# Attention over a graph plus a mixture-of-experts layer: scores made key by query, with a running elementwise maximum and the values product 16 units behind

**Trace summary.** How to read it: one execution, slowest core, us unless ns; L and a number is a source line. 1 busy time by engine, 2 the same in 40 slices (tenths; PEclk the granted TensorE clock), 3 DMA queues, 4 the chain that set the end, 5 groups by cost and what they waited for, 6 DMA issues and landing times.

```text
span 792.7 us, 16848 instructions
## 1 busy us (share of the span) xinstructions
PE 775.1 (98%) x5676; PEld 724.1 (91%) x5676; DVE 505.1 (64%) x1579; ACT 400.0 (50%) x655; POOL 49.4 (6%) x122
## 2 busy tenths in 40 slices
PE   5999999999999999999999999999999799999998
PEld 4889999999999999999999999999998799999998
DVE  5855666666666666666666667666666776544444
ACT  5865434545554445455543545555444466544543
POOL 6500000000000000000000000000000410000000
PEclk9999999999999999999999999999999999999999
DMA  8000000000000000000000000000001100000000
GB/s 265 2 23 22 23 23 23 0 21 21 21 21 21 21 13 8 21 21 21 21 21 21 16 5 21 21 21 21 21 0 54 54 14 16 27 26 13 26 26 26
DMA packets 14342, 21.27 MB, mean 27 GB/s; under 512 B 2160, under 2 KB 10736, under 8 KB 14320
## 3 DMA queue, kind: packets, MB, share of 16 engines
q1 hardware_dynamic: 13504, 20.39, 8.2%
q10 hardware_dynamic: 816, 0.59, 0.2%
HBM read 17.57 MB, written 3.41 MB: 26 GB/s over the span
## 4 chain that ended last, share of the span: by engine, by line
PE 94%; DVE 3%; ACT 1%; issue 1%; DMA 1%; POOL 0%; SPq 0%; DVEq 0%; ACTq 0%
PE score_ps L410 12%; PE score_ps L412 11%; PE score_ps L411 11%; PE attn_ps L509 10%; PE attn_ps L511 10%; PE attn_ps L510 10%; PE turn_ps L495 9%; PE attn_ps L410 3%; PE attn_ps L411 3%; PE attn_ps L412 3%; PE turn_ps L411 1%; PE turn_ps L412 1%; PE turn_ps L410 1%; PE q_ps L410 1%; PE q_ps L411 1%; PE q_ps L412 1%
## 5 line engine op out<-in xcount | busy, mean ns | idle before, releaser
L659 ACT ACTIVATE probsT_hi<-turn_ps 128x512 fp32r<-128x512 f32 (+1 forms) x182 | 103.1, 566 | 272.7 <-PE turn_ps L495 272.7
L509 PE MATMUL attn_ps<-v_hi,probsT_hi 128*128 128x258 f32 x676 | 204.7, 303 | 4.4 <-DVE probsT_lo L842 4.4
L510 PE MATMUL attn_ps<-v_lo,probsT_hi 128*128 128x256 f32 x676 | 190.8, 282 | 0.0
L511 PE MATMUL attn_ps<-v_hi,probsT_lo 128*128 128x258 f32 x676 | 190.7, 282 | 0.0
L887 DVE CUSTOM_DVE_ANT_0 probs<-score_ps,no_edge 128x512 f32<-128x512 f32 (+1 forms) x182 | 118.5, 652 | 105.2 <-PE score_ps L412 92.1
L842 DVE TENSOR_TENSOR probsT_lo<-turn_ps,probsT_hi 128x512 fp32r<-128x512 f32 (+1 forms) x182 | 118.8, 653 | 64.9 <-ACT probsT_hi L659 63.7
L410 PE MATMUL score_ps<-xnT_hi,qT_hi 128*128 128x512 f32 (+1 forms) x364 | 140.4, 386 | 0.9 <-DVE chunk_max L887 0.7
L412 PE MATMUL score_ps<-xnT_hi,qT_lo 128*128 128x512 f32 (+1 forms) x364 | 137.5, 378 | 0.0
L411 PE MATMUL score_ps<-xnT_lo,qT_hi 128*128 128x512 f32 (+1 forms) x364 | 136.2, 374 | 0.0
L509 PEld LDWEIGHTS attn_ps<-v_hi,probsT_hi 128*128 128x128 f32 x676 | 127.7, 189 | 5.6 <-DVE probsT_lo L842 5.6
L510 PEld LDWEIGHTS attn_ps<-v_lo,probsT_hi 128*128 128x128 f32 x676 | 128.6, 190 | 0.0
(11 more groups left out here) (154 smaller groups left out, 1232.9 us busy)
## 6 DMA issues: line engine op xcount, KB each, us to landing
edges_sb<-in_edges SPq DMA_DIRECT2D x25, 416.0 KB, 3.1
tokens<-in_x SPq DMA_DIRECT2D x6, 512.0 KB, 9.2
out<-tokens SPq DMA_DIRECT2D x12, 256.0 KB, 2.1
no_edge<-in_w2T SPq DMA_DIRECT2D x1, 1024.0 KB, 5.6
probs<-in_w1T SPq DMA_DIRECT2D x1, 1024.0 KB, 5.3
probs<-in_edges SPq DMA_DIRECT2D x1, 416.0 KB, 9.0
tokens<-in_x SPq DMA_DIRECT2D x1, 256.0 KB, 3.6
probs<-in_wq ACTq DMA_DIRECT2D x1, 256.0 KB, 4.0
```

The lines of the kernel that those rows point to most:

```text
L509: pe.matmul(attn_ps[t][:, 0:VW], hi, v, start=(key_tile == 0), stop=False)
L510: pe.matmul(attn_ps[t][:, 0:D], hi, v_lo[:, key_tile * VW:key_tile * VW + D], start=False, stop=False)
L511: mm = pe.matmul(attn_ps[t][:, 0:VW], lo, v, start=False, stop=end)
L659: return a.activation(dst, src, ACT.Copy)
```

**Starting point.**

| | us or share |
|---|---|
| measured, median of 3 | 794.4 us |
| the profiled execution, span of the page | 792.7 us |
| PE busy | 775.1 us (98%) |
| DVE busy | 505.1 us (64%) |
| ACT busy | 400.0 us (50%) |
| POOL busy | 49.4 us (6%) |
| steps of the attention loop, 67.5 to 610 us: PE / DVE / ACT / POOL busy | 541.7 / 363.2 / 261.3 / 13.2 us of 542.5 |
| change-over to the feed-forward part, 610 to 640 us: PE busy | 25.6 of 30 us |
| feed-forward part, 640 to 792 us: PE busy | 149.4 of 152 us |
| first stage, 0 to 45 us: PE / DVE / ACT busy | 36.2 / 31.3 / 32.8 us |
| transposes of the probabilities (L495) | 676 of 128x128 |
| fp32r products of 512 columns in the scores (L410 to L412) | 1092, of which 936 full and 156 of 256 columns |
| granted TensorE clock | 1.00 throughout |

**Computes.**

```python
def gnn(n, adj, Wq, Wk, Wv):              # n = layernorm(x), x is 3327 x 256
    q, k, v = n @ Wq.T, n @ Wk.T, n @ Wv.T
    mask = adj.T                          # 0.5% of the entries are edges
    scores = where(mask, q @ k.T, -1e30)
    attn = where(mask, softmax(scores, axis=1), 0)
    return attn @ v

def ffn(t, router_w, w1, b1, w2, b2):     # t = layernorm(x), 64 experts, top 2, all with the same weights
    probs = softmax(t @ router_w.T)       # top-2 gates; an expert keeps its first 256 tokens
    y = gelu(t @ w1.T + b1) @ w2.T + b2   # hidden width 1024
    return y * (sum of the kept gates of the token)

x = x + gnn(layernorm(x), adj, Wq, Wk, Wv)
out = x + ffn(layernorm(x), ...)
```

**Change tried.** The scores now have keys on the partitions: one unit is 256 keys by 256 queries, laid out as 128 x 512, and a block of 256 queries has 13 units; there are 169 units in all. So the probabilities come out as the values product wants them and the transposes are gone; in exchange the maximum over keys runs across partitions. VectorE adds the mask into a slot of a ring of 17 slots, keeps an elementwise maximum over the block's units in PSUM, and after the last one TensorE turns that maximum (4 transposes), VectorE reduces it over keys, and TensorE spreads it over all partitions (2 transposes) into shift_ps. Then VectorE subtracts it from each unit, ScalarE takes the exponential twice (as the high half and in full), GpSimd makes the low half, and TensorE's values product follows 16 units behind the scores. ScalarE makes the mask of every unit. The router takes six tiles at once, every third block. The tokens leave the on-chip memory: x is loaded again for each block, and the sum and the turned, normalised tokens are stored to DRAM and loaded for the feed-forward part, which no longer normalises and turns them. All loops are written out. The core of the diff (the first stage works on two tiles at a time, which is left out, as are the feed-forward bodies and the rest of the router, which keep their operations):

```diff
-tokens = sb("tokens", [P, TILES * D], F32)
-probs = sb("probs", [P, 2, KEYS], F32)
+    UNITS = TILES // 2
+    BLOCKS = TILES // 2
+    ALL = BLOCKS * UNITS
+    W = 2 * B
+    LAG = 3
+    DEPTH = UNITS + LAG
+    SHIFT_AT = DEPTH - 2
+    RING = DEPTH + 1
+ring = sb("ring", [P, RING * W], F32)
+pT_hi = sb("pT_hi", [P, 3, W], F32R)
+pT_lo = sb("pT_lo", [P, 3, W], F32R)
...
+x1_out = nc.dram_tensor("x1_out", [BLOCKS, P, 2 * D], F32)
+xhatT_out = [nc.dram_tensor(f"xhatT_out{i}", [BLOCKS, P, KC * B], F32) for i in range(2)]
...
@@ SyncE
+    def store_x1(c):
+        sp.wait_ge(attn_taken, 2 * c + 2)
+        sp.dma_start(x1_out[c], x1[:, c % 2].rearrange("p t d -> p (t d)")).then_inc(x1_stored, 16)
+    def store_xhatT(c):
+        sp.wait_ge(router_split, c + 1)
+        for half, part in zip(xhatT_out, (rT_hi, rT_lo)):
+            sp.dma_start(half[c], part[:].bitcast(F32).rearrange("p k b -> p (k b)")).then_inc(xhatT_stored, 16)
+    def load_xhatT(b):
+        at = (b + 1) % 2
+        if b < 2:
+            sp.wait_ge(scores_ready, ALL - UNITS * (1 - b))
+        else:
+            sp.wait_ge(hidden_ready, FP * (b - 1))
+        sp.wait_ge(xhatT_stored, 32 * (b + 1))
+        for half, part in zip(xhatT_out, (qT_hi, qT_lo)):
+            sp.dma_start(part[:, at].bitcast(F32).rearrange("p k b -> p (k b)"), half[b]).then_inc(xhatT_in[at], 16)
...
@@ GpSimd
+    def first_mask(u):
+        pool.wait_ge(edges_in[0], 16)
+        at_least(pool, masked, u - 1)
+        g.tensor_scalar(no_edge[:, u % 2], edges_sb[:, u * W:(u + 1) * W], -NO_EDGE, NO_EDGE,
+                        ALU.mult, ALU.add).then_inc(first_masks, 1)
+    def probs_lo(h):
+        pool.wait_ge(exp_out, h + 1)
+        at_least(pool, values_done, h - 2)
+        g.tensor_tensor(pT_lo[:, h % 3], slot(h), pT_hi[:, h % 3], ALU.subtract).then_inc(probs_split, 1)
+    def step(s):
+        b, u = divmod(s, UNITS)
+        if 0 <= s - SHIFT_AT < ALL:
+            probs_lo(s - SHIFT_AT)
+        if u == 4 and b >= 2:
+            second_norm(b - 2)
+    for s in range(UNITS, ALL + UNITS):
+        step(s)
+    for p in range(FP):
+        pool.wait_ge(w2_hi_out, p + 1)
+        pair = slice(2 * p, 2 * p + 2)
+        g.tensor_tensor(w2T[1][:, pair], pair_slot[p], w2T[0][:, pair], ALU.subtract).then_inc(w2_split, 1)
+        pool.wait_ge(w1_hi_out, p + 1)
+        pair = slice(p * B, (p + 1) * B)
+        g.tensor_tensor(w1T[1][:, :, pair], w1nat[:, :, pair], w1T[0][:, :, pair], ALU.subtract) \
+            .then_inc(w1_split, 1)
+    for s in range(ALL + UNITS, ALL + SHIFT_AT):
+        step(s)
+    second_norm(BLOCKS - 1)
...
@@ TensorE
-    def turn_probs(m, t, g):
-        if g in (0, HEAD // CHUNK):
-            pe.wait_ge(exp_done, 2 * m + 1 + (g > 0))
-        at_least(pe, probs_split, CH * m + g - 1)
-        ps = turn_ps[(CH * t + g) % 2]
-        for j in range(width(g) // P):
-            at = g * CHUNK + j * P
-            mm = pe.transpose(ps[:, j * P:(j + 1) * P], probs[:, t, at:at + P], ident[:])
-        mm.then_inc(probs_turned, 1)
-    def values(m, t, g):
-        pe.wait_ge(probs_split, CH * m + g + 1)
-        if g == 0:
-            at_least(pe, attn_taken, m - 1)
-        s = (CH * t + g) % 2
-        last = width(g) // P - 1
-        for j in range(last + 1):
-            key_tile = g * (CHUNK // P) + j
-            hi, lo = probsT_hi[:, s, j * P:(j + 1) * P], probsT_lo[:, s, j * P:(j + 1) * P]
-            v = v_hi[:, key_tile * VW:(key_tile + 1) * VW]
-            end = g == CH - 1 and j == last
-            pe.matmul(attn_ps[t][:, 0:VW], hi, v, start=(key_tile == 0), stop=False)
-            pe.matmul(attn_ps[t][:, 0:D], hi, v_lo[:, key_tile * VW:key_tile * VW + D], start=False, stop=False)
-            mm = pe.matmul(attn_ps[t][:, 0:VW], lo, v, start=False, stop=end)
-        mm.then_inc(values_done, 1)
+    def scores(s):
+        b, u = divmod(s, UNITS)
+        if u == 0:
+            pe.wait_ge(q_split, b + 1)
+        at_least(pe, masked, s - 1)
+        for i in range(2):
+            keys = slice((2 * u + i) * P, (2 * u + i + 1) * P)
+            for k in range(KC):
+                mm = split_product(score_ps[s % 2][:, i * B:(i + 1) * B],
+                                   (xnT_hi[:, k, keys], xnT_lo[:, k, keys]),
+                                   (qT_hi[:, b % 2, k], qT_lo[:, b % 2, k]), k == 0, k == KC - 1)
+        mm.then_inc(scores_ready, 1)
+    def turn_max(b):
+        pe.wait_ge(block_max_ready, b + 1)
+        for t in range(2):
+            for i in range(2):
+                at = i * B + t * P
+                mm = pe.transpose(max_ps[:, (2 * t + i) * P:(2 * t + i + 1) * P], block_max[:, at:at + P], ident[:])
+        mm.then_inc(max_turned, 1)
+    def spread_max(b):
+        pe.wait_ge(max_cols_ready, b + 1)
+        at_least(pe, shifted, UNITS * b)
+        for t in range(2):
+            mm = pe.transpose(shift_ps[:, t * P:(t + 1) * P], max_cols[:, t], ident[:])
+        mm.then_inc(max_spread, 1)
+    def values(h):
+        c, u = divmod(h, UNITS)
+        pe.wait_ge(probs_split, h + 1)
+        for t in range(2):
+            if u == 0:
+                at_least(pe, attn_taken, 2 * c - 1 + t if c else 0)
+            for i in range(2):
+                m = 2 * u + i
+                at = i * B + t * P
+                hi, lo = pT_hi[:, h % 3, at:at + P], pT_lo[:, h % 3, at:at + P]
+                pe.matmul(attn_ps[t][:, 0:VW], hi, v_tiles[0][:, m], start=(m == 0), stop=False)
+                pe.matmul(attn_ps[t][:, 0:D], hi, v_tiles[1][:, m, 0:D], start=False, stop=False)
+                mm = pe.matmul(attn_ps[t][:, 0:VW], lo, v_tiles[0][:, m], start=False, stop=(m == TILES - 1))
+        mm.then_inc(values_done, 1)
+    def step(s):
+        b, u = divmod(s, UNITS)
+        if s < ALL:
+            scores(s)
+        if u == 0 and b <= BLOCKS:
+            turn_max(b - 1)
+        if u == 1 and b <= BLOCKS:
+            spread_max(b - 1)
+        if u == 5 and b + 1 < BLOCKS:
+            queries(b + 1)
+        if u == 7 and b >= 2:
+            turn_xhat(b - 2)
+        if u == 9 and b >= 2:
+            logits(b - 2)
+        if u == 11 and batch_in(b) is not None:
+            ranks(batch_in(b))
+        if s >= DEPTH:
+            values(s - DEPTH)
...
+    last = len(BATCHES) - 1
+    for b in range(BLOCKS):
+        hidden(b)
+        if b == 0:
+            turn_xhat(BLOCKS - 1)
+        if b == 1:
+            logits(BLOCKS - 1)
+        if b == 2:
+            ranks(last - 1)
+        if b == 5:
+            ranks(last)
+        if b < BLOCKS - 1:
+            output(b)
+        else:
+            last_output(b)
...
@@ ScalarE
-    def make_mask(n, t, half):
-        act.wait_ge(edges_in, 16 * n)
-        at_least(act, scores_taken, CH * (n - 1))
-        keys = slice(half * (KEYS // 2), (half + 1) * (KEYS // 2))
-        ins = a.activation(no_edge[:, t, keys], edges_sb[:, keys], ACT.Copy, bias=NO_EDGE, scale=-NO_EDGE)
-        if half:
-            ins.then_inc(mask_ready, 1)
-    def exps(m, t, parts=(0, 1)):
-        act.wait_ge(minus_max_ready, m + 1)
-        for i in parts:
-            part = probs[:, t, (0, HEAD)[i]:(HEAD, KEYS)[i]]
-            a.activation(part, part, ACT.Exp, bias=minus_max[:, t:t + 1]).then_inc(exp_done, 1)
-    def probs_hi(m, t, g):
-        act.wait_ge(probs_turned, CH * m + g + 1)
-        at_least(act, values_done, CH * m + g - 1)
-        s = (CH * t + g) % 2
-        copy(probsT_hi[:, s, 0:width(g)], turn_ps[s][:, 0:width(g)]).then_inc(probs_hi_out, 1)
+    def make_mask(s):
+        b, u = divmod(s, UNITS)
+        act.wait_ge(edges_in[b % 2], 16 * (b // 2 + 1))
+        act.wait_ge(masked, s - 1)
+        at = (b % 2) * TILES * B + u * W
+        a.activation(no_edge[:, s % 2], edges_sb[:, at:at + W], ACT.Copy, bias=NO_EDGE, scale=-NO_EDGE) \
+            .then_inc(masks, 1)
+    def exps(h):
+        act.wait_ge(shifted, h + 1)
+        at_least(act, values_done, h - 2)
+        a.activation(pT_hi[:, h % 3], slot(h), ACT.Exp).then_inc(exp_hi_out, 1)
+        a.activation(slot(h), slot(h), ACT.Exp).then_inc(exp_out, 1)
+    def step(s):
+        b, u = divmod(s, UNITS)
+        if s + 1 < ALL:
+            make_mask(s + 1)
+        if 0 <= s - SHIFT_AT < ALL:
+            exps(s - SHIFT_AT)
+        if u == 5 and b >= 2:
+            normalise(b - 2)
+        if u == 6 and b + 1 < BLOCKS:
+            queries_hi(b + 1)
+        if u == 8 and b >= 2:
+            router_hi(b - 2)
+        if u == 7 and batch_in(b) is not None:
+            router_exps(batch_in(b))
+    act.wait_ge(scores_ready, ALL)
+    for p in range(FP):
+        w2_hi(p)
+        w1_hi(p)
+    for s in range(ALL + UNITS, ALL + SHIFT_AT):
+        step(s)
+    router_exps(len(BATCHES) - 2)
+    normalise(BLOCKS - 1)
...
@@ VectorE
-    def take_scores(n, t, g):
-        if isinstance(n, int) and n < 2:
```

(238 more changed lines are left out.)

894 lines of the change are left out of this document (352 added, 542 removed).

**After the run.** The edit cost 0.68% of the run time.

The changed kernel takes 800.5 us (median of 5, 799.4 to 802.1) against 794.6 us: ratio 1.0068, 95% interval 1.005 to 1.0086. It is slower by 0.7%, where 757 us was forecast. Its profiled execution has a span of 800.3 us. The experiments are set against 794.5 us for the kernel before, the median of 13 runs.

The account below looks back on a forecast made before the run. TensorE was taken to bound the attention steps, busy 541.7 of 542.5 us. 794.4 - 65 - 7 + 20 + 9 + 4 = 755 us, rounded up to 757 us for small chains at block ends; range 738 to 784.

Parts of the forecast that it names:

- The work that leaves TensorE: Attention steps and feed-forward part: transposes go, transposes of maxima come, scores become 256-column products; net 65 us less work.
- 20 for stalls: Attention blocks, mainly with router batches: VectorE's dependent chain, stretched by GpSimd working in every unit, gives back 20 us.
- 9 at the change-over: End of attention: last low half waits behind eight weight halves on GpSimd, ScalarE normalises before its first gelu; 9 us.
- 4 in the first stage: First stage: VectorE gets one pass more, costing 4 us.
- 7 for gaps: Attention steps: short gaps at each turn of chunk, estimated at 0.3 us a step, should go; 7 us less.
- the feared mutual hold-up in each unit: Attention units: GpSimd and VectorE delay each other, one needing over 3.3 us a unit; 840 us; slower overall given 0.06.

Follow-up runs that it names:

- the kernel with both edits: The changed kernel with router instructions spread over the block and the feed-forward weights' low halves made by VectorE, not GpSimd: 765.3 us, ratio 0.964 to the kernel before.

**Why the prediction was wrong.**

The forecast was 757 us, faster by 37; the kernel became slower by 6 (800.5 against 794.6 us).

**The main cause.** In three of the twelve timed blocks of 256 queries, the ones with a router batch, VectorE runs six, three and four router instructions of 128x384 in a row, later six small ones and a chain of eight, in its one queue. Behind them stand the sum that empties the attention accumulator, the shift for which ScalarE and with it the router's input wait, and the maximum of the block, and TensorE waits in turn: 4.6, 4.6 and 2.2 us, where an ordinary block has one wait of 1.05 us. Twice in such a block its granted clock is 0.50, the lower of its two levels (1.2 GHz), for 3.4 or 6.8 us each time. So these blocks take 57.9, 56.8 and 56.7 us where the ordinary ones take 41.7: 46 us together. With the same router instructions put one to three at a time between the units, the blocks took 45.6 us (and mostly 42.6 us those behind) and the kernel 771.3 us. This alone turns a loss of 6 us into a gain of 23 us over the kernel before. It works in two ways, which the runs separate in part. Of the 15 to 16 us that a batch costs, 5 to 7 us go when GpSimd's pass is cut short, so that it no longer stretches the router's instructions; in rows they still cost 8 to 10 us. Spread out, with hardly any stretching either, they cost about 5 us.

**The work that leaves TensorE was right.** The forecast had 65 us of work less, with the transposes gone. Counting TensorE's instructions in both traces at their pace (0.229 us for 512 columns, about 0.12 for 256, 0.11 for a transpose) gives an estimate of 765 us of work before and 700 after: 65 us less. The rest of the spans is time in which TensorE didn't progress at full pace: about 28 us before, 100 us after. The forecast allowed 26 us more of it (20 for stalls, 9 at the change-over, 4 in the first stage, less 7 for gaps), and it is 72 us more. By stage, each figure good to 2 or 3 us:

| time not spent at full pace (estimate, us) | before | after |
|---|---|---|
| first stage, to 67 us | 11 | 14 |
| attention blocks, three with a batch | 7 for all | 49 |
| attention blocks, the others | | 15 |
| end of the attention part | 7 | 17 |
| feed-forward part | 3 | 6 |

**The step that failed: the 20 us allowed for the stalls of the batches.** The prediction saw that VectorE's dependent chain would add some 10 us of work to each of three blocks, on top of 34 us of 40 filled, and that GpSimd would stretch it, and allowed 20 us for all stalls. Measured, the three blocks alone are 46 us longer than ordinary ones. The work was not the trouble: an ordinary block fills 29.6 us of VectorE's 41.7, and the longest with a batch 44.0 of 57.9. The prediction compared amounts of work, and the price goes by position: a row of instructions delays whatever stands behind it in the queue, however idle the engine is elsewhere in the block. Six router instructions, 4.5 us, ahead of the sum that empties the accumulator made TensorE wait 4.6 us, where in ordinary blocks it doesn't wait for that sum at all; the chain of eight, 4.0 us, ahead of the block's maximum made it wait 2.2 us.

**GpSimd and VectorE: right in kind, a part in size.** Four router instructions of each batch, with both inputs in SBUF, took 1.62, 1.28, 1.29 and 1.52 us beside GpSimd's pass instead of 0.55. With GpSimd's pass cut to 64 of its 512 columns (the rest of the low half left at zero) they took 0.68 us or less, the batch blocks 50.1 to 51.7 us, and the kernel 778.2 us. So 5 to 7 of the 15 to 16 extra microseconds of a batch come from GpSimd, through longer rows and through the waits and half clock behind them. Ordinary blocks stayed at 41.7 us, so GpSimd's shorter pass did nothing else for them; whether it helped the batch blocks in another way, no run separates. The mask and the shift, each with one operand in PSUM, kept 0.68 to 0.69 us with GpSimd at work in every unit: the feared mutual hold-up in each unit, the way to 840 us, didn't happen. The Trainium skill, "SBUF — State Buffer", section "Who interferes with whom", says that a VectorE instruction with two SBUF inputs contends with a GpSimd instruction that reads SBUF, and one with at most one SBUF input outside the two-port modes doesn't. The trace agrees: 1.62 us for the comparison of two SBUF tiles and 0.68 us for the shift.

**The clock: its fall was not in the prediction at all.** The kernel before ran at clock 1.00 throughout, and the prediction priced waits by their own length. In the changed kernel TensorE had the half clock for 44 us in seven stretches, each beginning in or near a long wait of TensorE; about 35 us of it met a TensorE with work, which at half pace is 17 us lost. In a block with a batch it is 4.6 to 5.9 of the 15 to 16 us; the longer waits are the other 10. The Trainium skill, "TensorE: Matmul & The Clock Gate", section "What's actually happening", gives 1.2 GHz for an idle array and 2.4 GHz for a busy one and nothing between; the trace shows only 0.50 and 1.00.

**Gaps at the turn of chunks: wrong, and of the other sign.** The forecast had 7 us of short gaps going. An ordinary block takes 41.7 us against 45.5 for the same work before, 3.8 us less, where the forecast's terms come to about 5. TensorE waits about 1.05 us in eight of the nine for the low half of the router's input: the high half on ScalarE comes behind two exponentials, these behind VectorE's shift. The ordinary blocks hold about 15 us of lost time.

**The end of the attention part: right in kind.** 9 us were put down for the eight weight halves on GpSimd and the late normalisation. TensorE waited 9.0 us for the last unit's low half, and 2.4 us more before the first feed-forward product, where ScalarE's first gelu started at 652.6 us, behind the late normalisation at 650.2 us (the trace names no engine for this wait; the low half of that gelu's output was done at 655.45 us and the product began at 655.55). The whole change-over and feed-forward part lost 13 us more than before. With the weights' low halves on VectorE the wait of 9.0 us was 3.85 us, but the kernel gained only 4 us (796.2 us): of the 5.2 us less, 0.9 went back into the clock, as more of its lower level met a TensorE with work, and 0.6 into the next wait. The 4 us for the first stage came out as 3.

**What to carry to other kernels.**

When work leaves the bounding engine, look for each place where it waits on a helper engine, and ask what stands ahead of that result in the helper's queue; a busy share of 66% says nothing about it. A long chain of small dependent instructions belongs between the units, a few at a time: here that was worth 29 us of 800 with not one instruction less, in part because the spread instructions hardly met GpSimd's pass any more. Batching the router's small instructions saves VectorE time (0.55 us for one of 384 columns, against six of 64 columns at 0.22 us each) and is paid for by TensorE, if the batch is put into the queue in one piece.

**What the runs showed of the hardware.**

- A wait of TensorE can cost more than its length. In the changed kernel the waits of 4.6 us had a stretch of 3.4 or 6.8 us at clock 0.50 in or right behind them, each of the six. In the kernel with the router's instructions spread out each of the three waits of 2.2 us was followed within 1.4 us by 3.4 us at 0.50, and waits of 1.05 us had none. The three waits of 2.19 us in the changed kernel (the first at 287.2 us) had none either, so the length of the wait alone doesn't decide it. The first stage shows the same: the changed kernel had a wait of 1.2 us there and no half clock, the kernel with both edits a wait of 1.2 us and, 2.4 us behind it, 3.4 us at 0.50.
- A VectorE instruction of 128x384 with both inputs in SBUF took up to 1.62 us instead of 0.55 beside a GpSimd instruction of 1.3 us, while a reduction of one SBUF tile (0.55 us) and sums with one input in PSUM (0.68 us) stayed as they were. GpSimd's own instruction took 1.51 us instead of 1.30 when it started just ahead of the one of 1.62 us.
